# Sorted blocks from the last gelu on, the dense expert jobs behind all of them, and two chunks' sums on GpSimd

## What was changed

The sorted blocks are turned and multiplied from the last gelu on: c's first half is made in three pieces around the first turnings, and c's second half in three pieces behind blocks 13, 14 and 15. The fourth chunk's router goes from behind block 1 to behind block 18, its exponentials on ScalarE behind block 21, and blocks' low parts no longer stand between its steps on VectorE. All 20 dense jobs come behind the sorted blocks. The rank of the third chunk is made inside the first y job of the fourth, the finding of blocks is parted in two around the second, and each scatter of the sorted rows waits for one half of the rows at a time. Of the three sums ("mix"), GpSimd takes chunks 0 and 1, and VectorE takes chunk 2, behind dense job 14.

```diff
-TURNED_EARLY, ROUTER_AFTER = 4, 1
-
-EXPERTS_AT = (7, 10, 13, 16, 19, 22, 25)
-MIXED_AFTER = ((18, 0), (19, 1), (19, 2))
-
-BESIDE_ROUTER = (7, 8, 9, 10)
+TURNED_EARLY = 4
+
+
+
+C_AFTER = {-2: (0, 0, 3), -1: (0, 3, 6), 0: (0, 6, 8), 13: (1, 0, 3), 14: (1, 3, 6), 15: (1, 6, 8)}
+
+ROUTER_AFTER, EXPONENTIALS_AFTER = 18, 21
+
+
+MIXED_BY_POOL, MIXED_AFTER = 2, ((10, 0), (14, 1), (14, 2))
 
...
@@ -1639,34 +1643,43 @@
                     yield from jobs_of("h", c, range(KW // 2, KW), "act")
                 if 0 < c < CHUNKS:
                     yield from jobs_of("router", c - 1, range(1), "dve")
-                if c < CHUNKS:
+                if c < SORTED:
                     yield from jobs_of("y", c, range(1), "dve")
                     if c:
                         yield from jobs_of("rank", c - 1, range(1), "dve")
                     yield from jobs_of("y", c, range(1, KD), "dve")
-                    if c == SORTED:
-                        yield "blocks", c, 0, "", 0
-                    if c + 1 < CHUNKS:
-                        yield from jobs_of("ao", c + 1, range(KD), "act")
+                    yield from jobs_of("ao", c + 1, range(KD), "act")
                     yield from jobs_of("gelu", c, range(KW), "act")
-                    yield from jobs_of("c", c, range(1), "act")
-                    if c == SORTED:
-                        yield from jobs_of("turned", c, range(TURNED_EARLY), "dve")
-                    yield from jobs_of("c", c, range(1, KD), "act")
-                    if c == SORTED:
-                        for i in range(TURNED_EARLY, BLOCKS + BLOCK_AHEAD):
-                            if i < BLOCKS:
-                                yield from jobs_of("turned", c, range(i, i + 1), "dve")
-                            if i >= BLOCK_AHEAD:
-                                yield from jobs_of("sorted", c, range(i - BLOCK_AHEAD, i - BLOCK_AHEAD + 1), "act")
-                            if i - BLOCK_AHEAD == ROUTER_AFTER:
-                                yield from jobs_of("router", c, range(1), "dve")
-                            if i - BLOCK_AHEAD in EXPERTS_AT:
-                                j = EXPERTS_AT.index(i - BLOCK_AHEAD)
-                                yield from jobs_of("experts", c, range(j, j + 1), "dve")
+                    yield from jobs_of("c", c, range(KD), "act")
+                elif c == SORTED:
+                    yield from jobs_of("rank", c - 1, range(1), "dve")
+                    yield from jobs_of("y", c, range(1), "dve")
+                    yield "blocks", c, 0, "", 0
+                    yield from jobs_of("y", c, range(1, KD), "dve")
+                    yield "blocks", c, 1, "", 0
+                    yield from jobs_of("gelu", c, range(KW), "act")
+                    yield "c_part", c, -2, "", 0
+                    yield from jobs_of("turned", c, range(TURNED_EARLY), "dve")
+                    yield "c_part", c, -1, "", 0
+                    for i in range(TURNED_EARLY, BLOCKS + BLOCK_AHEAD):
+                        if i < BLOCKS:
+                            yield from jobs_of("turned", c, range(i, i + 1), "dve")
+                        done = i - BLOCK_AHEAD
+                        if done >= 0:
+                            yield from jobs_of("sorted", c, range(done, done + 1), "act")
+                        if done >= 0 and done in C_AFTER:
+                            half, first, end = C_AFTER[done]
+                            if end < KW:
+                                yield "c_part", c, done, "", 0
+                            else:
+                                yield from jobs_of("c", c, range(half, half + 1), "act")
+                        if done == ROUTER_AFTER:
+                            yield from jobs_of("router", c, range(1), "dve")
+                        if done == EXPONENTIALS_AFTER:
+                            yield "exponentials", c, 0, "", 0
                 else:
                     yield "bring", SORTED, 0, "", 0
-                    for j in range(len(EXPERTS_AT), TT * 5):
+                    for j in range(TT * 5):
                         yield from jobs_of("experts", c - 1, range(j, j + 1), "dve")
                         for after, i in MIXED_AFTER:
                             if j == after:
...
 
+            def rank(ps, c):
+                pe.wait_ge(d["picked"], c + 1)
+                if c == 0:
+                    pe.wait_ge(d["ld_order"], 48)
+                nc.tensor.matmul(ps[:, 0:TT * NE], earlier_row, either_expert, start=True, stop=True)
+                return nc.tensor.matmul(ps[:, TT * NE:2 * TT * NE], every_row, either_expert, start=True, stop=True)
+
             block_expert = []
             for stage, c, i, e, n in part:
-                if stage in ("mix", "blocks", "bring"):
+                if stage in ("mix", "blocks", "bring", "exponentials"):
+                    continue
+                if stage == "c_part" or (stage == "c" and c == SORTED):
+
+                    half, first, end = C_AFTER[i] if stage == "c_part" else next(v for v in C_AFTER.values() if (v[0], v[2]) == (i, KW))
+                    if first == 0:
+                        weights(f"Wc{c * QC // S}")
+                        ps_of_c = bank("act", number["c", c, half])
+                    for k in range(first, end):
+                        pe.wait_ge(d["parts"], split_no["gelu", c, k])
+                        w = parts(WcA, ALL, k, ALL) if half == 0 else parts(WcB, ALL, c * QC // S, k, ALL)
+                        mm = mm3(ps_of_c, w, parts(hT, ALL, k, ALL), k == 0, k == KW - 1)
+                    if end == KW:
+                        mm.then_inc(d["a_full"], 1)
                     continue
                 ps = bank(e, n)
...
                 if stage == "rank":
-                    pe.wait_ge(d["picked"], c + 1)
-                    if c == 0:
-                        pe.wait_ge(d["ld_order"], 48)
-                    nc.tensor.matmul(ps[:, 0:TT * NE], earlier_row, either_expert, start=True, stop=True)
-                    mm = nc.tensor.matmul(ps[:, TT * NE:2 * TT * NE], every_row, either_expert, start=True, stop=True)
+                    if c == SORTED - 1:
+                        continue
+                    mm = rank(ps, c)
                 if stage == "base":
                     for k in range(KD):
                         mm = nc.tensor.transpose(ps[:, k * P:k * P + P], x1T[:, k, i * P:i * P + P], ident)
...
                         mm = mm3(ps, parts(w2, ALL, k, cols_), parts(hT, ALL, k, ALL), k == 0, k == KW - 1)
+                        if c == SORTED and i == 0 and k == 4:
+
+                            rank(bank("dve", number["rank", c - 1, 0]), c - 1).then_inc(d["v_full"], 1)
                 if stage == "gelu" and i < HALVES_FIRST and c == SORTED:
                     if i == 0:
...
                     ins.then_inc(d["pw_added"], 1)
-                if stage == "router":
+                if stage == "exponentials" or (stage == "router" and c < SORTED):
                     act.wait_ge(d["rt_sub"], c + 1)
                     nc.scalar.activation(dl[:, :, :], dl[:, :, :], ACT.Exp).then_inc(d["rt_exp"], 1)
...
-                        pool.wait_ge(d["scattered"], 16 * TT * (2 * c + k))
-                    nc.gpsimd.tensor_copy(crow[:, :, D].bitcast(U32), result_row[:, c, k, :]).then_inc(d["tailed"], 1)
-                    nc.gpsimd.tensor_copy(crow[:, :, D + 1], share[:, c, k, :]).then_inc(d["tailed"], 1)
-                    pool.wait_ge(d["tailed"], 2 * (2 * c + k + 1))
-                    for t in range(TT):
-                        nc.gpsimd.indirect_dma_start(
-                            room[:, :], bass.IndirectOffsetOnAxis(ap=place_in[:, c, k, t:t + 1], axis=0),
-                            crow[:, t, :], None).then_inc(d["scattered"], 16)
+                    for half, sent in enumerate((d["sent_low"], d["sent_high"])):
+
+                        if c or k:
+                            pool.wait_ge(sent, 16 * (TT // 2) * (2 * c + k))
+                        t0 = half * (TT // 2)
+                        at = slice(t0, t0 + TT // 2)
+                        nc.gpsimd.tensor_copy(crow[:, at, D].bitcast(U32), result_row[:, c, k, at]).then_inc(d["tailed"], 1)
+                        nc.gpsimd.tensor_copy(crow[:, at, D + 1], share[:, c, k, at]).then_inc(d["tailed"], 1)
+                        pool.wait_ge(d["tailed"], 2 * (2 * (2 * c + k) + half + 1))
+                        for t in range(t0, t0 + TT // 2):
+                            nc.gpsimd.indirect_dma_start(
+                                room[:, :], bass.IndirectOffsetOnAxis(ap=place_in[:, c, k, t:t + 1], axis=0),
+                                crow[:, t, :], None).then_inc(sent, 16)
             for i in range(BLOCKS):
                 pool.wait_ge(rows_sem[i % ROW_RING], 16 * (i // ROW_RING + 1))
                 pool.wait_ge(d["a_out"], number["sorted", SORTED, i] + 1)
```

(75 more changed lines are left out.)

## What the kernel has to compute

```python
def _L1_cond_ref(...):
    h = gelu(x @ fc1_w.T + fc1_b)                  # 1024 hidden units
    return concatenate([h @ fc2_w.T + fc2_b, h @ We.T + be])   # 192 + 64 columns: "c"

def _L1_ffn_ref(hidden_states, router_w, expert_weights):
    x = hidden_states.reshape(-1, H)
    probs = softmax(x @ router_w.T)                # 8 experts
    topk_vals, topk_idx = top_k(probs, 2)
    topk_w = topk_vals / (topk_vals.sum(-1, keepdims=True) + 1e-06)
    expert_out = einsum('nh,eho->eno', x, expert_weights)
    combined = the two chosen experts' rows of expert_out
    out = ((combined + remap_bias) * weights).sum(axis=0)

x = x + _L0_ffn_ref(_L0_cond_ref(x, ...), ...)
x = x + _L1_ffn_ref(_L1_cond_ref(x, ...), router_w, expert_weights)
```

## Baseline

| | before |
|---|---|
| time, median of 3 | 493.22 us (492.3 to 494.13) |
| the profiled execution's own time | 493.22 us |
| its span | 491.3 us |
| TensorE busy | 459.5 us (94%) |
| VectorE busy | 387.5 us (79%) |
| ScalarE busy | 261.6 us (53%) |
| GpSimd busy | 89.8 us (18%) |
| granted clock of TensorE, mean | 0.992 |

### Profiler output for the unedited kernel

One profiled execution on the slowest core, in us unless ns is written; L12 is line 12 of the kernel. 1 busy time (PEld: TensorE's weight loads), 2 busy tenths in 40 slices (PEclk: granted clock), 3 DMA queues, 4 the chain that ended last, 5 costly groups with the idle time before them and its releaser, 6 DMA issues.

```text
span 491.3 us, 7680 instructions
## 1 busy us (share of the span) xinstructions
PE 459.5 (94%) x2511; PEld 319.3 (65%) x2511; DVE 387.5 (79%) x760; ACT 261.6 (53%) x513; POOL 89.8 (18%) x96
## 2 busy tenths in 40 slices
PE   6999899999999999887999999999999999999990
PEld 3545554455455544434888888888888878899980
DVE  7998899999899999884876677747873779375377
ACT  4026588688869776863544554345353524365500
POOL 1003101001110212000100014400450024067720
PEclk9999999999999999999999999999999999999996
DMA  7800020999500000011151210111010101646358
GB/s 227 219 1 0 1 86 1 353 321 323 158 1 0 2 2 0 1 28 59 54 129 43 87 43 32 55 44 43 24 65 1 43 24 65 174 141 206 119 192 274
DMA packets 23840, 44.74 MB, mean 91 GB/s; under 512 B 7938, under 2 KB 17794, under 8 KB 23522
## 3 DMA queue, kind: packets, MB, share of 16 engines
q1 hardware_dynamic: 21154, 36.93, 24.6%
q0 software_dynamic: 2640, 7.24, 4.1%
HBM read 34.76 MB, written 23.00 MB: 118 GB/s over the span
## 4 chain that ended last, share of the span: by engine, by line
PE 45%; DVE 2%; DMA 2%; POOL 1%; issue 1%; ACT 0%; SPq 0%; DVEq 0%; POOLq 0%
PE psG L1689 5%; PE psG L1691 5%; PE psG L1690 5%; PE psS L1689 4%; PE psS L1691 4%; PE psS L1690 4%; PE psO L1689 2%; PE psO L1691 2%; PE psO L1690 2%; PE psM L1689 2%; PE psM L1691 2%; PE psM L1690 2%; DVE attT L2000 1%; POOL expert_rows L1916 1%; DMA expert_rows<-crow,place_in 1%
## 5 line engine op out<-in xcount | busy, mean ns | idle before, releaser
L727 ACT ACTIVATE Pr<-psS 128x512 f32<-128x512 f32 x128 | 69.8, 602 | 33.2 <-PE psS L579 32.7
L812 DVE SCALAR_TENSOR_TENSOR Pr<-Pr,few_W 128x1024 f32<-128x1024 f32 x64 | 80.5, 1265 | 2.2 <-ACT Pr L727 2.1
L804 DVE TENSOR_REDUCE few_Qa<-psG 128x2 fp32r<-128x512 f32 x116 | 74.3, 681 | 5.6 <-PE psG L564 5.4
L562 PE MATMUL psG<-few_KG,QG 128*128 128x512 f32 x116 | 53.1, 501 | 3.1 <-DVE few_Qa L804 3.1
L579 PE MATMUL psS<-few_QAT,few_KP 128*128 128x512 f32 x128 | 48.1, 451 | 4.4 <-ACT Pr L727 2.9
L1940 DVE TENSOR_TENSOR hT_lo<-V,hT_hi 128x512 fp32r<-128x512 f32 x64 | 44.4, 693 | 2.2
L564 PE MATMUL psG<-Mneg,few_identb 128*128 128x512 bf16 x116 | 45.2, 390 | 0.0
L1938 DVE CAST hT_hi<-V 128x512 fp32r<-128x512 f32 x64 | 27.4, 427 | 18.1 <-ACT V L1875 11.1
L435 POOL TENSOR_TENSOR few_Qa<-Qn,few_Qa 128x256 fp32r<-128x256 f32 x16 | 16.4, 1028 | 124.8 <-ACT few_Qa L669 124.8
L579 PEld LDWEIGHTS psS<-few_QAT,few_KP 128*128 128x128 f32 x128 | 20.6, 190 | 26.8 <-issue 20.0
L1894 POOL TENSOR_TENSOR cT_lo<-attT,cT_hi 128x1024 fp32r<-128x1024 f32 x4 | 10.6, 2654 | 133.2 <-ACT cT_hi L1825 133.2
(11 more groups left out here) (312 smaller groups left out, 1155.1 us busy)
## 6 DMA issues: line engine op xcount, KB each, us to landing
expert_rows<-blank_dram SPq DMA_DIRECT2D x8, 1548.0 KB, 23.6
block_rows<-expert_rows SPq DMA_DIRECT2D x31, 129.0 KB, 2.4
back<-expert_results SPq DMA_DIRECT2D x6, 512.0 KB, 6.4
staged<-w_dram SPq DMA_DIRECT2D x4, 512.0 KB, 4.5
x1T<-xT_dram SPq DMA_DIRECT2D x4, 512.0 KB, 4.2
staged<-ew_dram SPq DMA_DIRECT2D x4, 512.0 KB, 3.6
out_dram<-attT SPq DMA_DIRECT2D x6, 256.0 KB, 2.6
few_idxb<-entries_by_query SPq DMA_DIRECT2D x8, 128.0 KB, 5.9
```

The costliest lines, as they stand in the source:

```text
L562: nc.tensor.matmul(o, QG[:, (u // 2) % 2, st * P:st * P + P], self.KG[:, u % 2, 2 * p:2 * p + 2, :], start=True, stop=False)
L727: nc.scalar.activation(Pr[:, i % JOBS, 512 * f:512 * f + 512], psS[:, f, :], ACT.Exp, scale=SCALE).then_inc(self.s["s_exp"], 1)
L804: nc.vector.tensor_reduce(self.Qa[:, f % SLOTS, st, 2 * p:2 * p + 2, 48], self.guard_bank(i)[0][:, p, :].rearrange("p (h t) -> p h t", h=2 ...
L812: nc.vector.scalar_tensor_tensor(pr, pr, FMAX, self.W[:, r, :], ALU.min, ALU.mult).then_inc(self.s["s_prob"], 1)
```

## On the chip

New time over old: 1.008, so slower.

| | before | after |
|---|---|---|
| time, median of 12 | 494.15 us (492.3 to 498.36) | 498.49 us (496.89 to 499.75) |
| the profiled execution's own time | 493.22 us | 497.57 us |
| its span | 491.3 us | 495.7 us |

The ratio after to before is 1.008, with a 95% interval of 1.0056 to 1.0104: the change makes the kernel 0.8% slower, some 4 us. The forecast was 486.0 us, faster.

A forecast was written before the change was run, and what follows sets the result against it. The prediction took TensorE to bound the kernel where the change acts. A shorter tail, minus 9 us at best, plus 2 us of TensorE stall gave about minus 7, so 486.0 us, range 482.0 to 490.5.

The forecast's parts named there:

- TensorE bounds the stretch, and its work stays the same, so it ends near 478.4 us again: From 470 us on: TensorE is busy 9.76 of 10 us; with the same products it should again end near 478.4 us.
- The block rows come some 4 us earlier: Ahead of the sorted blocks: rows that landed at 420.6 us come some 4 us earlier through earlier rank and halved scatter waits.
- The router's chain costs TensorE 2 us: Behind block 18: VectorE's router chain lets no blocks in between and waits for exponentials behind block 21; TensorE stalls 2 us.
- GpSimd's last scatter lands by 463 us, and its four additions end near 477: GpSimd's 31 scatters take 39 us, landed by 463; four additions of 2.65 us end near 477, just before TensorE.
- The copies back run beside the dense jobs, and VectorE's sum of chunk 2 ahead of the last five jobs is free: Copies of sorted results run beside 20 dense jobs; VectorE adds the third chunk ahead of the last five, without added time.
- Some 4 us behind TensorE's last product: At the kernel's end: two sums of about 0.5 us and a store of about 2.6 us remain, instead of 12.9 us.
- The way to the other side: Blocks keep GpSimd's scatter pace, begin no earlier; dense jobs start near 468 us, giving about 497 us; chance of slower 0.07.

## Afterwards

### Why the prediction was wrong

The main cause of the slower time is the router of the fourth chunk, which the change puts behind block 18 with its exponentials behind block 21 and with no block's low part between its steps on VectorE. (A block is 128 rows of the first three chunks, sorted by expert, and TensorE can multiply it only when VectorE has made its low part; the dense jobs are the fourth chunk's products.) TensorE runs out of split blocks for 4.76 us. With the low parts of seven blocks let in ahead of the exponentials and between the steps, and nothing else altered, the kernel took 491.91 us, 0.9962 of before, where the change as it is took 1.008 of before: the router's order costs about 1.2%, 6 us, more than the whole loss. A second, smaller cause, some 3 us, is the place of VectorE's sum of chunk 2, ahead of the last dense jobs.

Step by step:

- *TensorE bounds the stretch, and its work stays the same, so it ends near 478.4 us again.* Right as to the work: with the low parts let in and the sum of chunk 2 put behind the last job (both alterations together) it ended at 478.9 us. Wrong for the change as it is, where two holes of 4.8 and 3.6 us came in and it ended at 490.0 us.
- *The block rows come some 4 us earlier.* Right: 416.7 us in place of 420.6.
- *The router's chain costs TensorE 2 us.* This is the step that failed first. The danger was named but not followed through: VectorE waited 2.88 us for exponentials that stood behind other jobs and behind a 1.28 us table load on ScalarE, and then needed 3.1 us for the rest of the chain (450.8 to 453.9 us). In the kernel before the same load ran at 429.2 us, ahead of the router's first steps on VectorE (from 430.6 us), and VectorE did not wait for the exponentials. TensorE had blocks for a part of the changed kernel's wait and chain, and lacked them for 4.76 us. On top came the clock: after that idle time the trace shows matmuls of 0.41 us in place of 0.28 until about 457.9 us, with a granted clock of 0.50 from 455 to 458 us. The mean of 0.83 over 450 to 460 us is half rate for some 3.4 us, and so about 1.7 us lost by this estimate. The forecast had no term for that. The levels are the two that the Trainium skill gives in "TensorE: Matmul & The Clock Gate", "What's actually happening", 1.2 GHz for an idle and 2.4 GHz for a busy TensorE; this trace agrees, as the granted clock was 1.00 ahead of the hole and 0.50 behind it. The table load's time is the one of the Trainium skill, "ScalarE: Activation LUTs", "What ACT_TABLE_LOAD costs", about 1283 ns; this trace agrees with 1.28 us.
- *GpSimd's last scatter lands by 463 us, and its four additions end near 477.* Wrong with the hole, as GpSimd idled 4.38 us for want of a block: the last scatter was issued at 467.2 us. With the low parts let in it was near: issued at 461.9 us, landed at 464.3. The additions took 2.4 us each, a little less than the 2.65 forecast, but ended at 485.0 us, and at 481.4 with both alterations, as the first chunk's copies back took long too: GpSimd's first addition began 5.6 and 6.8 us after the first copy was issued.
- *The copies back run beside the dense jobs, and VectorE's sum of chunk 2 ahead of the last five jobs is free.* The copies did run beside them; the sum is the second step that failed. The six copies of 512 KB move 3.1 MB at some 350 GB/s; the last, which is chunk 2's, landed 12.8 us after the first was issued (469.8 to 482.6 us), and VectorE came to its sum at 481.0 us. It waited 1.75 us, added for 4.65 us, and only then took up the last jobs' sums; TensorE, with the four banks that the kernel gives these jobs all full, waited 3.6 us. Of the 4.65 us some 2.2 came from GpSimd's additions at the same time, which the forecast did not count: behind them the same two additions took 2.46 us. With that sum alone put behind the last job the kernel took 494.96 us, 1.0019 of before, about 3 us less than the change. Since VectorE follows the kernel's list of jobs in order, the sum with the latest input belongs at the end.
- *Some 4 us behind TensorE's last product.* Mis-sized. In the changed kernel 5.7 us were left (490.0 to 495.7 us), of which the last store took 3.8 and not 2.6. With both alterations 8.4 us were left (478.9 to 487.3 us): two dense sums of 0.5 us, then chunk 2's two additions, 2.44 and 1.23 us, and their store, 3.6 us.
- *The way to the other side.* A slower time near 497 us, with blocks that begin no earlier and go at the pace of GpSimd's scatters, was forecast as the strongest rival. 498.49 us came, but not in that way, so that the two numbers are close is chance: the first block was scattered at 421.7 us in place of 429.0, TensorE's two waits were for VectorE, and GpSimd waited for blocks.

With both alterations together the kernel took 489.61 us, 0.9896 of before: without TensorE's two waits on VectorE the change does gain, 1% and not the 1.5% forecast. Which of its other parts bring that gain was not run apart. The separate savings, about 6 and 3 us, add up to the 9 us that both saved together, as far as the intervals tell.

### What to carry to other kernels

When a long chain of small steps is moved on an engine that also feeds TensorE, work out how many jobs TensorE has in stock and compare that with the whole chain, with its waits on other engines included, and let the feeding steps in between where the stock is shorter. An idle time of some microseconds on TensorE is to be costed with the slower clock behind it. And in an in-order list, put a job that waits for the latest transfer behind those whose inputs come sooner.

### What the runs showed of the hardware

VectorE's and GpSimd's additions of two tiles in SBUF held each other up. In the changed kernel GpSimd added from 475.35 us for 9.67 us without a break; VectorE's first addition began at 482.72 us, just behind the start of GpSimd's last, and took 3.40 us, until 486.1, which is 1.1 us past GpSimd's end at 485.0. The next took 1.2 us. The two engines' additions in the changed kernel, by tile (ns, shortest, median and longest):

```profile
L1971 POOL TENSOR_TENSOR attT<-attT,back x4: 2372/2395/2397, 475.3 to 482.7; 128x1024 f32<-128x1024 f32 x4
L2050 DVE TENSOR_TENSOR attT<-attT,back x2: 1225/2306/3386, 482.7 to 486.1; 128x1024 f32<-128x1024 f32 x2
```

The kernel with both alterations shows it again: GpSimd's last addition ended at 481.4 us (471.74 and 9.65 us), and VectorE's, begun at 480.04, took 2.44 us, until 482.5. With the sum put last alone, behind GpSimd's end, both of VectorE's took 1.2 us. With the low parts let in alone it came the other way round: VectorE's addition began first, at 477.21 us, and took 1.24 us, and GpSimd's, begun at 477.3, took 3.28 us in place of 2.4. The Trainium skill, "SBUF — State Buffer", "SBUF: two separate sides", calls the port pair that the two engines share an exclusive lock, held for a whole instruction; these traces agree, as VectorE's addition, begun second, ended both times some 1.1 us after GpSimd's, near its own time of 1.2 us. VectorE's dense sums, which read one operand from PSUM, kept their 0.48 us beside GpSimd.
